# Unmasked attention: row maxima sent per quarter of the heads instead of per half, second pass 8 steps behind the first

## The edit

For the unmasked attention a unit becomes four heads (UNITS 4), so that SU, the steps of a unit, goes from 8 to 4, and LAG = SU + 4 from 12 to 8. The order of the heads, the place of their maxima in NM and the points at which SyncE issues loads and weight pieces follow from this; the masked attention of the first layer keeps its form.

```diff
--- before.py
+++ after.py
@@ -166,7 +166,7 @@
     NG1 = TPB * NH * NK // HALF
     HPG = HALF // NK
     PER = NG1 // STEPS
-    UNITS = 2
+    UNITS = 2 if masked else 4
     HGU = NHG // UNITS
     SU = STEPS // UNITS
     GU = NG1 // UNITS
@@ -290,7 +290,7 @@
 
         if masked:
             return 0, h
-        return h % HPU // 4, h // HPU * 4 + h % 4
+        return h % 8 // 4, h // 8 * 4 + h % 4
 
     def rows_at(side, n):
         return slice(side * SIDE, side * SIDE + n)
@@ -300,14 +300,18 @@
         if masked:
             return [4 * hg + j for j in range(4)]
         w, x = divmod(hg, 2)
-        return [HPU * w + 4 * side + 2 * x + c for side in range(2) for c in range(2)]
+        return [8 * w + 4 * side + 2 * x + c for side in range(2) for c in range(2)]
+
+    def row_of(h):
+
+        return h if masked else h // 8 * 8 + h % 4 // 2 * 4 + h % 8 // 4 * 2 + h % 2
 
     def group(n):
 
         if masked:
             return n % TPB, [n // TPB * HPG + j for j in range(HPG)]
         w, n = divmod(n, GU)
-        return n // 2 % 2, [HPU * w + 4 * (n % 2) + n // 4]
+        return n // 2 % 2, [w // 2 * 8 + 4 * (n % 2) + 2 * (w % 2) + n // 4]
 
     Q_ROWS = [[r for r, term in enumerate(TERMS) if term[0] == i] for i in range(3)]
     K_ROWS = [[r for r, term in enumerate(TERMS) if term[1] == i] for i in range(3)]
@@ -718,8 +722,8 @@
                 load(b, share)
         for v in range(UNITS * B):
             b, heads, _ = unit_of(v)
-            if BUFS <= b + 1 < B and b > 0:
-                load(b + 1, v % UNITS)
+            if BUFS <= b + 1 < B and b > 0 and v % (UNITS // SHARES) == 0:
+                load(b + 1, v % UNITS // (UNITS // SHARES))
             for i in range(3):
                 if not masked:
                     sp.wait_ge(*nm_rest.at(3 * v + i + 1))
@@ -733,7 +737,8 @@
                     sp.dma_start(QS[b % BUFS][first:first + 1, slots, :].rearrange("p h (t n) -> p (h t) n", t=TPB),
                                  NMp[v % 2][i][side * n:(side + 1) * n, :]).then_inc(nm_loaded[v % 2].semaphore, 16)
             if not masked:
-                k.load_piece(sp, "l1v", v, UNITS * B)
+                if v % 2 == 0:
+                    k.load_piece(sp, "l1v", v // 2, UNITS * B // 2)
         if masked:
             for i, ready in enumerate((c_part.at(1), c_part.at(2), c_rest.at(2))):
                 sp.wait_ge(*ready)
@@ -799,7 +804,7 @@
             g = b * NG1 + n
             t, heads = group(n)
             dve.wait_ge(*p1_psum.at(g + 1))
-            dve.tensor_reduce(NM[:, b, heads[0]:heads[0] + HPG, t], bank[g % 2][:, :].rearrange("p (j n) -> p j n", j=HPG),
+            dve.tensor_reduce(NM[:, b, row_of(heads[0]):row_of(heads[0]) + HPG, t], bank[g % 2][:, :].rearrange("p (j n) -> p j n", j=HPG),
                               AX.X, ALU.max, negate=True).then_inc(p1_max.semaphore, 1)
 
         for i in range(ALL + LAG + 1):
```

## The program it belongs to

```python
def _L1_xattn_ref(x, context, w_qkv, w_proj, b_proj):
    NUM_HEADS = 16
    B, N, C = x.shape
    H = NUM_HEADS
    D = C // H
    scale = D ** (-0.5)
    qkv = (x @ w_qkv.T).reshape(B, N, 3, H, D).transpose(2, 0, 3, 1, 4)
    q, k, v = (qkv[0], qkv[1], qkv[2])
    N_c = context.shape[1]
    kv = context.reshape(B, N_c, 2, H, D).transpose(2, 0, 3, 1, 4)
    extra_k, extra_v = (kv[0], kv[1])
    k = jnp.concatenate([extra_k, k], axis=2)
    v = jnp.concatenate([extra_v, v], axis=2)
    attn = jnp.einsum('bhnd,bhmd->bhnm', q * scale, k).astype(jnp.float32)
    attn = jax.nn.softmax(attn, axis=-1)
    out = jnp.einsum('bhnm,bhmd->bhnd', attn, v)
    out = out.transpose(0, 2, 1, 3).reshape(B, N, C)
    return out @ w_proj.T + b_proj
```

## Baseline

| What | Value |
|---|---|
| Time, median of 3 runs | 1126.46 us (1125.95 to 1132.18) |
| The profiled execution, its own time | 1122.92 us |
| Its span in the profile | 1121.2 us |
| PE busy | 993.1 us (89%) |
| DVE busy | 820.7 us (73%) |
| ACT busy | 637.6 us (57%) |
| POOL busy | 399.1 us (36%) |
| L802 DVE row maxima, x128 | 81.8 us, 685 ns each |
| L555 ACT exponentials, x64 | 65.1 us, 1024 ns each |
| L368 PE first pass, x128 | 52.0 us, 439 ns each |

### Profiler output for the unedited kernel

The page is one execution under the profiler, slowest core; times in us unless marked ns, Lnnn a source line. Parts: engine busy times, 40 slices in busy tenths (PEclk is TensorE's granted clock), DMA queues, the critical chain, the costliest instruction groups (busy, mean ns, idle before and its releaser), DMA issues.

```text
span 1121.2 us, 18182 instructions
## 1 busy us (share of the span) xinstructions
PE 993.1 (89%) x5974; PEld 719.5 (64%) x5974; DVE 820.7 (73%) x1978; ACT 637.6 (57%) x1592; POOL 399.1 (36%) x620
## 2 busy tenths in 40 slices
PE   5688999999769998778999999994999899999587
PEld 4357887888413335656777777773677667668465
DVE  7855898988677872699998998768555566664663
ACT  3273666766317775457788787782244566665121
POOL 9231222111121110236677766765001444444200
PEclk9697999999859999899999999996899999999789
DMA  5630211111153310300000000306002000000000
GB/s 211 141 121 1 76 39 38 42 64 62 33 169 82 82 40 20 151 1 1 1 1 1 1 1 1 151 1 270 1 1 77 1 1 1 1 1 1 1 1 20
DMA packets 32253, 53.55 MB, mean 48 GB/s; under 512 B 4192, under 2 KB 24448, under 8 KB 31008
## 3 DMA queue, kind: packets, MB, share of 16 engines
q1 hardware_dynamic: 29616, 50.03, 13.3%
q10 hardware_dynamic: 2544, 2.36, 0.7%
HBM read 45.33 MB, written 6.88 MB: 47 GB/s over the span
## 4 chain that ended last, share of the span: by engine, by line
PE 67%; DVE 13%; ACT 9%; issue 5%; DMA 2%; POOL 1%; SPq 1%; DVEq 0%; ACTq 0%
PE psum L1731 9%; PE psum L1354 8%; PE psum L1364 7%; ACT region_d L1793 4%; PE psum L2431 3%; PE psum L2484 3%; PE psum L2415 3%; PE psum L1761 3%; PE psum L412 2%; PE psum L368 2%; PE psum L2398 2%; PE psum L2393 2%; DVE region_d L1929 2%; ACT region_c L1810 2%; PE psum L1717 2%
## 5 line engine op out<-in xcount | busy, mean ns | idle before, releaser
L1731 PE MATMUL psum<-gated_parts 128*128 128x512 f32 x768 | 193.6, 404 | 17.0 <-DVE region_d L1929 13.2
L1731 PEld LDWEIGHTS psum<-gated_parts 128*128 128x128 f32 x768 | 139.2, 191 | 67.7 <-DVE region_d L1929 34.6
L2022 POOL TENSOR_TENSOR region_d<-region_d 128x256 f32<-128x256 f32 x126 | 94.8, 752 | 92.5 <-DVE region_d L1929 90.6
L1423 ACT ACTIVATE rounds_work<-psum,region_c 128x512 f32<-128x512 f32 x128 | 84.6, 688 | 27.9 <-PE psum L1354 25.8
L802 DVE TENSOR_REDUCE work<-psum 128x1 f32<-128x512 f32 x128 | 81.8, 685 | 21.7 <-PE psum L368 20.3
L1354 PE MATMUL psum<-parts,split 128*128 128x512 f32 x384 | 95.8, 399 | 0.0
L1364 PE MATMUL psum<-parts,split 128*128 128x512 f32 x384 | 93.3, 392 | 0.0
L1793 ACT ACTIVATE region_d<-psum,gated_work 128x128 f32<-128x128 f32 x256 | 76.1, 450 | 26.8 <-issue 22.2
L1477 DVE TENSOR_TENSOR parts<-rounds_work,parts 128x1024 fp32r<-128x1024 f32 x64 | 76.2, 1219 | 17.9 <-POOL parts L1545 16.8
L1545 POOL CAST parts<-rounds_work 128x1024 fp32r<-128x1024 f32 x32 | 33.9, 1059 | 151.0 <-ACT rounds_work L1423 151.0
L1793 ACT ACTIVATE region_d<-psum,ctx 128x128 f32<-128x128 f32 x256 | 73.2, 376 | 25.2 <-PE psum L1731 15.6
(11 more groups left out here) (434 smaller groups left out, 2164.1 us busy)
## 6 DMA issues: line engine op xcount, KB each, us to landing
rounds_work<-cw_rows SPq DMA_DIRECT2D x32, 256.0 KB, 3.4
region_a<-in_l1v SPq DMA_DIRECT2D x8, 512.0 KB, 4.0
region_b_last<-in_l1o SPq DMA_DIRECT2D x1, 4096.0 KB, 12.3
region_a<-in_l2f SPq DMA_DIRECT2D x1, 4096.0 KB, 12.4
region_b_last<-in_l3f_small SPq DMA_DIRECT2D x1, 4096.0 KB, 19.6
region_a<-in_l3f SPq DMA_DIRECT2D x1, 2080.0 KB, 7.3
region_c<-in_l0f SPq DMA_DIRECT2D x1, 2076.0 KB, 12.2
region_c<-in_l3x SPq DMA_DIRECT2D x1, 2048.0 KB, 7.9
```

The costliest lines, as they stand in the source:

```text
L1423: act.activation(H[g % 2][:, f, :], bank[f], ACT.Gelu_apprx_tanh, bias=W("b1")[:, (g % E) * FT + f:(g % E) * FT + f + 1]).then_inc(h_ready ...
L1731: ins = pe.matmul(bank[2 * (n % 2) + c], src[a][:, t * P:(t + 1) * P], weights[b][:, piece(c)], start=m == 0, stop=m == len(PASSES) - 1)
L2022: pool.tensor_tensor(tile[:, 0:2, :], tile[:, 0:2, :], tile[:, 2:4, :], ALU.add).then_inc(k.pool_chain, 1)
```

## On the chip

Run time went up by 0.56%.

The changed kernel is slower: 1133.32 us median of 20 runs (1125.35 to 1153.29) against 1126.36 us of the kernel before in the same jobs, a ratio of 1.0056 with a 95% interval of 1.0033 to 1.0080, which is 6.3 us.

A forecast was written before the change was run, and what follows sets the result against it. The prediction took unmasked attention as bound by one engine after another, with VectorE's row maxima pacing the first pass alone. Its terms, -2.6 - 5.8 + 6.3 + 1.0 = -1.1 us, gave 1125.3 us, range 1121.0 to 1129.5.

The forecast's parts named there:

- the work is the same, except for eight more turns and 48 more small issues, off the path unless a landing comes late: Unmasked attention, 8 + 56 + 8 steps instead of 12 + 52 + 12: the added turns and issues were given no time of their own.
- The front: Start of the second pass: at 331.3 instead of 333.88 us, 2.6 us gained and not 5.5, as loads issue until 325.6.
- two terms of the forecast: Before the second pass starts: six issues of the first maxima take 4.1 us, and their landing about 1.7 us.
- Both passes in flight: Middle of the unmasked attention: four more steps of both passes cost 6.3 us, and small waits add 1 us.
- the 1.0 for waits at landings: Middle units: a 6.4 us round trip against four steps of 6.3 leaves a small wait, 1 us for eight more units.
- The end: Second pass alone, last steps: four steps of 1.45 us fall away, 5.8 us gained.
- The rival for slower: Queue sending maxima, loads and weights: four units come 0.7 us later, every unit waits in full, 3.7 us on top, 1129 us.
- The way to faster: Sending of maxima: smaller transfers issue faster than 0.67 us each, the round trip hides, and the time is near 1121 us.

## Review

### Why the prediction was wrong

The forecast was 1125.3 us (1121.0 to 1129.5), 1.1 us less than before. Measured were 1133.3 us against 1126.4, a ratio of 1.0056 (1.0033 to 1.0080), outside the range.

The main cause of the loss is the place of the turns. A turn is TensorE's transpose of a unit's row maxima before they are sent; with units of four heads (quarters) there are 16 of them, with units of eight (halves) 8. TensorE runs its list in order, and each turn stands between the matmuls of the first pass and those of the second and waits for the last row maximum; one in four also stands right behind the making of the values and waits for ScalarE to copy them. That costs 0.78 us a sequence at the full clock (25.51 us against 24.73). The changed kernel also spends more time at the half clock: 166.3 us in the mean of 19 executions against 150.1 us in 69 of the kernel before. Three measurements show that the place of the turns is what costs the time. With quarter units but the second pass still 12 steps behind the first, as in the kernel before, it took 1133.1 us, ratio 1.0071 (1.0047 to 1.0096), so the quartering alone loses all of it. With nothing but eight more turns and their waits added to the kernel before, it took 1131.4 us, ratio 1.0045 (1.0022 to 1.0069). With quarter units 12 steps behind, whose turns stand behind the second pass's matmuls and two steps and more from the values, so that they wait for nothing, it took 1126.6 us, ratio 1.0013 (0.9987 to 1.0038), a loss no longer measurable.

The step that failed is "the work is the same, except for eight more turns and 48 more small issues, off the path unless a landing comes late". Issues and landings were indeed off the path; the turns were on it. The trace of the kernel before had the price: four steps with a turn took 6.14 us, four without 5.94, and the eight steps of a half took 12.64 us with the making of the values in them and 12.09 without, so what TensorE does between the passes adds to the stage. The second fault is of the same step: the sum was made at the clock of the kernel before, and no term or range allowed for the clock to move.

Point by point, from the two profiles:

- The front. Forecast: the second pass starts 2.6 us sooner, since the queue is busy with loads until 325.6. Right in mechanism: it starts 3.4 us sooner behind the first pass (14.6 us instead of 18.0). The rest is two terms of the forecast: the six issues took 3.8 us and not 4.1, and the landing came 1.1 us behind the last of them and not 1.7.
- Both passes in flight. Forecast: +6.3 us for four more steps and +1.0 for waits. Measured: from the start of the second pass to the last turn 93.7 us instead of 82.4, +11.3. Four steps at the full clock are 6.1. Ten more us at the half clock cost 10 x (1 - 6.14 / 9.34) = 3.4. The quartering at 0.78 us a sequence is 2.3 in three sequences, less 0.5 for the half of the kernel before that had waited for a landing (12.54 us instead of 12.09). The sum is 11.3. The forecast had the four steps about right; the 1.0 for waits at landings was spent on waits that did not come, and the turns and the clock, 5.7 us, had no term.
- The end. Forecast: -5.8 us. Measured: -4.1 (13.8 us instead of 17.9), as two of its steps fell to the half clock.
- The projections behind them: 19.6 us instead of 18.2 (436.5 to 456.1, and 434.2 to 452.4), again with more half clock.
- Sum in the stage: -3.4 + 11.3 - 4.1 + 1.4 = +5.2 us, of the 6.3 us between the profiled spans.
- The rival for slower, a queue of transfers too full, gave 1129 us by a mechanism that did not occur: in the middle of the stage no second pass waits for a landing, and two quarter kernels that send the same transfers, one with the turns in front of the second pass's matmuls and one with them behind, took 1133.1 and 1126.6 us.
- The way to faster was smaller transfers being issued faster. They were, at 0.61 us apiece instead of 0.67, and the landing waits of middle units did vanish, but that was worth some 0.5 us.

How the loss divides between clock and steps is less certain than its cause. Within one kernel, a further us at the half clock goes with 0.39 us of time; by that, 6.3 of the 7.5 us between the means of the changed kernel and the kernel before are the clock and 1.2 the steps. For the kernel before with eight more turns it is 2.1 and 2.9. Attempts to keep the clock up by extra matmuls, light or heavy, did not hold it, so no run has the change at a constant clock. What lengthens the time at the half clock is not shown. The waits of the turns are not the whole of it: the kernel before with eight more turns and the quarters with turns that wait for nothing have the same 155 us there, and still lie 3.9 us apart in their means (1131.0 and 1127.1 us). And since the kernel before was never run with its own turns moved, it is open whether quarters are as good as halves when both have them late.

The Trainium skill, "TensorE: Matmul & The Clock Gate", Part 1 on the clock gate, says that the throttled state is the default and activity releases it, that the low stretch varies from run to run, and that for modelling the ramp costs under 1% of a typical kernel's span. This case agrees on the second: executions of the kernel before lie between 0.924 and 0.942 of the full clock. On the first it does not agree as far as the profile's busy time goes: for 13.7 us in which the profile of the changed kernel shows TensorE busy all the time the clock stayed at 1.2 GHz. On the third, this kernel falls back to the lower clock several times and is there for 150 us of 1126; at 0.39 us each that is an estimate of 59 us, 5% of the span. Only the difference between the two kernels, 16 us more at the half clock and 6.3 us of time, is under 1%, and it is most of the effect here.

### What to carry to other kernels

When a change cuts a unit of work in two, count what each unit puts into the in-order list of the busiest engine, and look in the trace at what that instruction waits for and what overlap it breaks; eight matmuls of 0.27 us cost 4.9 us where they stood. Place it where its input has long been there: behind the other pass's matmuls and away from the values, 16 turns cost no more than the 8 of the kernel before in their old place. And where TensorE bounds the stage, a difference of half a per cent needs the granted clock of many executions, since one profile shows only one of the lengths that the low stretch can have.

### What the runs showed of the hardware

- TensorE stayed at 1.2 GHz for 13.7 us (332.0 to 345.7) in which the profile calls it busy all the time, in the changed kernel; with extra matmuls in the kernel before the granted clock was 0.52 over 31 us of which it was busy in 30.2. Busy time in the profile is no measure of what brings the clock back.
- Executions of one kernel differ by what they spend at the half clock: 19 of the changed kernel's 20 range from 146 to 189 us there and from 1125.4 to 1141.2 us of time, in step with each other.
- Extra matmuls in TensorE's idle time, meant to keep the clock up, made no kernel faster: the kernel before went from 1126 us to 1133.5 and 1138.6, the changed one stayed at 1133.0 and 1134.1. Where eight stood behind the last wait before the first pass, they began at the half clock (0.50 from 312 to 316 us) and the first pass began at 321.6 us instead of 315.9. Where nine began sooner, they were over 2.6 us before the loads landed, and the clock fell to the half all the same, within 1 us of the first pass's start.
